# A LoRA and prompt-pooling kernel: row 0 loaded alone, register loads spread, six early rows, and POOL taking part of the odd rows' rests

**Profile.** How to read it: one execution, slowest core, us unless ns; L and a number is a source line. 1 busy time by engine, 2 the same in 40 slices (tenths; PEclk the granted TensorE clock), 3 DMA queues, 4 the chain that set the end, 5 groups by cost and what they waited for, 6 DMA issues and landing times.

```text
span 116.3 us, 2490 instructions
## 1 busy us (share of the span) xinstructions
PE 102.6 (88%) x606; PEld 81.6 (70%) x606; DVE 99.3 (85%) x244; ACT 81.5 (70%) x168; POOL 28.8 (25%) x84
## 2 busy tenths in 40 slices
PE   7939999999999999993999989999899989989930
PEld 2718788996989778881587666777687767767820
DVE  5724999999778899999839999968999999999980
ACT  1966755687699999984172877878878889885300
POOL 6736852235766682100030210000000000000000
PEclk9999999999999999999589999999999999999995
DMA  3999999999999999920002406413445253345463
GB/s 89 256 312 379 385 377 383 377 376 379 377 375 377 369 386 374 322 71 0 6 0 93 180 21 252 177 51 144 183 180 182 88 206 144 130 168 186 180 229 135
DMA packets 16104, 25.87 MB, mean 223 GB/s; under 512 B 1256, under 2 KB 10024, under 8 KB 16090
## 3 DMA queue, kind: packets, MB, share of 16 engines
q1 hardware_dynamic: 15912, 25.44, 61.6%
q10 hardware_dynamic: 178, 0.27, 0.8%
HBM read 17.25 MB, written 8.39 MB: 220 GB/s over the span
## 4 chain that ended last, share of the span: by engine, by line
DVE 42%; PE 32%; issue 11%; DMA 6%; ACT 5%; SPq 1%; DVEq 0%
DVE o L819 18%; PE psum L418 13%; DVE yl L773 10%; PE psum L493 8%; DMA xT<-in_x_t 6%; DVE x L722 5%; PE psum L427 4%; DVE tT L711 3%; PE psum L436 3%; ACT yh L616 2%; PE psum L468 2%; PE psum L472 2%; DVE rz L847 2%; ACT tT L582 2%; ACT tanh L589 1%
## 5 line engine op out<-in xcount | busy, mean ns | idle before, releaser
L493 PE MATMUL psum<-yh,q 128*128 128x258 f32 x128 | 34.9, 304 | 3.8 <-DVE o L819 3.3
L418 PE MATMUL psum<-xT,wsel 128*128 128x256 f32 x128 | 30.6, 382 | 1.9 <-DMA xT<-in_x_t 1.9
L493 PE MATMUL psum<-yl,q 128*128 128x258 f32 x128 | 32.1, 282 | 0.0
L493 PEld LDWEIGHTS psum<-yh,q 128*128 128x128 f32 x128 | 24.3, 190 | 8.7 <-issue 8.3
L624 ACT ACTIVATE q<-psum 128x512 fp32r<-128x512 f32 x32 | 19.1, 597 | 14.7 <-PE psum L472 14.6
L773 DVE SCALAR_TENSOR_TENSOR yl<-x,g_col,yh 128x258 fp32r<-128x258 f32 x64 | 29.3, 483 | 0.1
L616 ACT ACTIVATE yh<-x,g_col 128x258 fp32r<-128x258 f32 x64 | 28.9, 501 | 0.2
L418 PEld LDWEIGHTS psum<-xT,wsel 128*128 128x128 f32 x128 | 24.0, 190 | 5.6 <-DMA xT<-in_x_t 2.4
L819 DVE SCALAR_TENSOR_TENSOR o<-psum,rz,x 128x256 f32<-128x256 f32 x64 | 27.1, 481 | 0.5 <-DVE rz L830 0.3
L493 PEld LDWEIGHTS psum<-yl,q 128*128 128x128 f32 x128 | 24.4, 191 | 0.0
L351 POOL COPY wsel<-wall 128x256 f32 x32 | 13.0, 416 | 15.6 <-PE psum L418 12.6
(11 more groups left out here) (96 smaller groups left out, 72.6 us busy)
## 6 DMA issues: line engine op xcount, KB each, us to landing
xT<-in_x_t SPq DMA_DIRECT2D x16, 512.0 KB, 8.1
x<-in_x_n SPq DMA_DIRECT2D x16, 512.0 KB, 9.5
out<-o SPq DMA_DIRECT2D x31, 256.0 KB, 2.0
out<-o SPq DMA_DIRECT2D x2, 128.0 KB, 2.1
o<-in_b_nat ACTq DMA_DIRECT2D x1, 200.0 KB
w_in<-in_w_pack SPq DMA_DIRECT2D x1, 196.5 KB, 2.5
n_arg<-n_part SPq DMA_DIRECT2D x8, 4.0 KB
m_arg<-m_part SPq DMA_DIRECT2D x8, 4.0 KB
```

Of the source, the lines that this page charges most:

```text
L418: last = nc.tensor.matmul(proj_ps[b // 2 % 2][:, b % 2 * S:(b % 2 + 1) * S], wsel[:, b % V, c, :], xT[:, b % RING, c, :], start=(c == 0), ...
L493: last = nc.tensor.matmul(pool_ps[SLOTS[b]][:, j, 0:DZ], q[:, b % V, s, j * P:(j + 1) * P], part_y[:, b % VY, s, :], start=(s + k == 0), s ...
```

**Old kernel.**

| | us |
|---|---|
| runs shown (3) | 120.59 median; 117.92, 120.59, 247.92 |
| profiled execution | 118.1 |
| its span, first to last instruction | 116.3 |
| busy: PE, DVE, ACT, POOL | 102.6, 99.3, 81.5, 28.8 |
| mean granted TensorE clock | 0.973 |

**Task.**

```python
x = x + einsum('bsr,bdr->bsd', einsum('bsd,brd->bsr', x, lora_A[lang]), lora_B[lang]) + lang_embed[lang][:, None]
scores = einsum('bsa,a->bs', tanh(x @ W1 + b1), v)
mask   = l <= j  (type 0),   l >= j  (type 1),   l != j  (type 2)
p      = softmax(where(mask, scores[:, None, :], -1e30), axis=-1)
x = x + einsum('bjl,bld->bjd', p, x) / sum(mask, axis=-1)[..., None]
```

**Change tried.**

- R0, the first row that is put out in pairs, is 6 instead of 10 (so twelve pairs, rows 6 to 29, and three slots from row 6 on).
- The number of rows whose yh and yl are made during the steps is NE = 6 instead of 8. Rows 6 and 7 follow: yh in ACT's output loop at b = 0 and 1, yl in DVE's at b = 2 and 3.
- ON_POOL is (7, 9, 11) instead of (11, 13, 15, 17).
- SP loads rows 0 and 1 of xT each by itself; b_nat is loaded by SP right behind them and no longer by ACT's queue.
- POOL reads two languages before the first selection instead of four; its memsets of x1's tails, `forbidden` and `rounds` stand behind the fourth selection; ACT waits for them at step 5 instead of before step 0.
- PE multiplies the embeddings by W1 behind row 0's projection; in its place stands one warm-up product. DVE's copy to biasL stands behind both adds to `wall`.
- In steps 12 to 15 PE loads one register more per step (the languages of rows 30, 31 and the types of rows 0, 1), so that none stand between step 15 and the last expansions; two warm-up products on bank 6 stand there.
- In a pair the outputs come straight after the reciprocal, the second half of row b+4's rest after them.
- For odd rows from 11 on POOL makes the second half of the rest with two instructions: half_y = x1 * g, then half_y - yh. It starts after the reciprocal of the pair five rows earlier; `pool_rows` waits for it. half_y lies in xT's first buffer.

```diff
-    R0 = 10
+    R0 = 6
+    NE = 6
-    ON_POOL = (11, 13, 15, 17)
+    ON_POOL = (7, 9, 11)
...
+        half_y = xT[:, 0, :, :].rearrange("p c n -> p (c n)")[:, 0:DZ]
...
+        def pool_half(b):
+            return R0 + LEAD < b < B and (b - R0 - LEAD) % 2 == 1
...
             sp.dma_start(ids_i[:], ids).then_inc(ids_loaded, 16)
-            load_xT(0, 2)
+            sp.dma_start(xT[:, 0, :, :], x_t[:, 0, :, :]).then_inc(xT_first, 16)
+            load_xT(1, 1)
+            sp.dma_start(b_in, b_nat).then_inc(b_loaded, 16)
             load_xT(2, 2)
...
             pool.wait_ge(ids_loaded, 16)
-            first = [language(b) for b in range(V)]
+            first = [language(b) for b in range(2)]
             pool.wait_ge(wall_ready, 3)
             for b in range(B):
-                select(b, first[b] if b < V else language(b))
+                select(b, first[b] if b < 2 else language(b))
                 if b == 3:
+                    nc.gpsimd.memset(x1[:, 0:B // 2, :, D:DZ], 1.0)
...
+            def half(b, k):
+                n = pool_halves(b)
+                pool.wait_ge(r_ready, k)
+                if n == 0:
+                    pool.wait_ge(projected, B)
+                    pool.wait_ge(g_ready, 2)
+                else:
+                    pool.wait_ge(half_ready, n)
+                nc.gpsimd.tensor_scalar(half_y, x1[:, b, 1, :], g_col[:, 1, 1, local(b):local(b) + 1], None, ALU.mult
+                                        ).then_inc(half_whole, 1)
+                pool.wait_ge(half_whole, n + 1)
+                pool.wait_ge(yh_ready, b + 1)
+                pool.wait_ge(pooled, b - VY + 1)
+                nc.gpsimd.tensor_tensor(yl[:, b % VY, 1, :], half_y, yh[:, b % VY, 1, :].bitcast(fp32), ALU.subtract
+                                        ).then_inc(half_ready, 1)
+
+            for b in range(R0, B - 2, 2):
+                if pool_half(b + LEAD + 1):
+                    half(b + LEAD + 1, R0 + 1 + (b - R0) // 2)
...
             def pool_rows(b):
                 pe.wait_ge(q_ready, b + 1)
                 pe.wait_ge(yl_ready, b + 1)
+                if pool_half(b):
+                    pe.wait_ge(half_ready, pool_halves(b) + 1)
...
                     project(b)
+                    if p == 0 and b == 0:
+                        for c in range(ND):
+                            last = nc.tensor.matmul(bank[1][:, 0:A], embT[:, c, :], w1[:, c, :], start=(c == 0), stop=(c == ND - 1))
+                        last.then_inc(bias_mm, 1)
                     if p >= 1:
                         langs.append(language(b - 2))
+                    if p >= NP - 4 and b % 2 == 0:
+                        of_step = p - NP + 4
+                        later.append(language(B - 2 + of_step) if of_step < 2 else kind_of(of_step - 2))
...
-            langs = [language(B - 2), language(B - 1)]
-            kinds = [kind_of(0), kind_of(1)]
+            langs, kinds = later[0:2], later[2:4]
+            pe.wait_ge(g_ready, 1)
+            keep_warm(2, 6)
             expand(B - 2, langs[0])
...
-                if EARLY_STEP <= p < EARLY_STEP + FIRST[1]:
+                if EARLY_STEP <= p < EARLY_STEP + NE:
                     high_y(p - EARLY_STEP)
...
+                if b < FIRST[1] - NE:
+                    high_y(NE + b)
...
             def low_y(b, s):
-                if b >= B:
+                if b >= B or pool_half(b) and s == 1:
                     return
...
                 nc.vector.reciprocal(rz[:], zc[:]).then_inc(r_ready, 1)
-                low_y(b + LEAD, 1)
                 divide(b, k)
                 divide(b + 1, k)
+                low_y(b + LEAD, 1)
                 for s in range(NS):
                     low_y(b + LEAD + 1, s)
...
+                if b in (2, 3):
+                    for s in range(NS):
+                        low_y(NE + b - 2, s)
```

More of the change, by code:

```diff
@@ L212, in lora_prompt_pool_kernel @@
         yl_ready = sem("yl_ready")
+        half_whole = sem("half_whole")
+        half_ready = sem("half_ready")
         pooled = sem("pooled")
@@ L225, in local, with pool_halves @@
             return b - FIRST[group(b)]
+        def pool_half(b):
+            return R0 + LEAD < b < B and (b - R0 - LEAD) % 2 == 1
+        def pool_halves(b):
+            return len([a for a in range(b) if pool_half(a)])
         def on_pool(b):
@@ L381, in _ @@
             pool.wait_ge(ids_loaded, 16)
-            first = [language(b) for b in range(V)]
+            first = [language(b) for b in range(2)]
             pool.wait_ge(wall_ready, 3)
             for b in range(B):
-                select(b, first[b] if b < V else language(b))
+                select(b, first[b] if b < 2 else language(b))
                 if b == 3:
+                    nc.gpsimd.memset(x1[:, 0:B // 2, :, D:DZ], 1.0)
+                    nc.gpsimd.memset(x1[:, B // 2:B, :, D:DZ], 1.0).then_inc(tails_ready, 1)
+                    for t, value in ((0, 1.0), (1, 0.0), (2, 2.0)):
+                        nc.gpsimd.memset(forbidden[:, t:t + 1], value)
+                    nc.gpsimd.memset(rounds[:, 0:1], ROUND)
+                    nc.gpsimd.memset(rounds[:, 1:2], -ROUND).then_inc(tails_ready, 1)
                     nc.gpsimd.affine_select(out=identb[:], in_=ones[:], compare_op=ALU.is_equal, fill=0.0, base=0,
@@ L410, in project @@
             def project(b):
-                if b % 2 == 0:
+                if b == 0:
+                    pe.wait_ge(xT_first, 16)
+                elif b == 1 or b % 2 == 0:
                     pe.wait_ge(xT_loaded[b // 2 % (RING // 2)], 16 * (b // RING + 1))
@@ L437, in score, with keep_warm @@
                                  start=(k == 0), stop=(k == SIZE[g] // 2 - 1)).then_inc(scored, 2)
-            def keep_warm(n):
+            def keep_warm(n, of=7):
                 for _ in range(n):
-                    nc.tensor.matmul(bank[7][:, :], nc.const_aps.tensor(1.0, (P, P), bf16),
+                    nc.tensor.matmul(bank[of][:, :], nc.const_aps.tensor(1.0, (P, P), bf16),
                                      nc.const_aps.tensor(1.0, (P, NS * S), bf16), start=True, stop=True)
@@ L501, in _ @@
             last.then_inc(G_done, 1)
-            for c in range(ND):
-                last = nc.tensor.matmul(bank[1][:, 0:A], embT[:, c, :], w1[:, c, :], start=(c == 0), stop=(c == ND - 1))
-            last.then_inc(bias_mm, 1)
+            keep_warm(1)
             pe.wait_ge(a_loaded, 16)
@@ L511, in _ @@
             keep_warm(2)
-            kinds = []
+            later = []
             for p in range(NP):
@@ L554, in _ @@
             act.dma_start(biasL[L:L + 1, F0:F0 + A], b1).then_inc(b1_loaded, 16)
-            act.dma_start(b_in, b_nat).then_inc(b_loaded, 16)
             act.wait_ge(consts, 1)
@@ L635, in _ @@
                 if p == 5:
+                    act.wait_ge(tails_ready, 3)
                     whole(0)
@@ L651, in _ @@
                     grow(0)
-                if p == NP - 1:
-                    for k in range(p - EARLY_STEP + 1, FIRST[1]):
-                        high_y(k)
             powers(0)
@@ L692, in _ @@
             nc.vector.tensor_scalar(hot[0:L, :, :], ids_f[:], part[0:L, :], None, ALU.is_equal)
-            dve.wait_ge(bias_mm, 1)
-            nc.vector.tensor_copy(biasL[0:L, F0:F0 + A], bank[1][0:L, 0:A]).then_inc(bias_in, 1)
             for c in range(ND):
@@ L700, in _ @@
                                         w1[:, c:c + 1, :].to_broadcast([P, L, A]), ALU.add).then_inc(wall_ready, 1)
+            dve.wait_ge(bias_mm, 1)
+            nc.vector.tensor_copy(biasL[0:L, F0:F0 + A], bank[1][0:L, 0:A]).then_inc(bias_in, 1)
             dve.wait_ge(signs_ready, 1)
@@ L792, in _ @@
                     fraction(0, 0)
+                low_t(p)
+                if p == 5:
                     fraction(0, 1)
-                low_t(p)
                 if p >= 1:
@@ L809, in _ @@
             add_lora(NP - 1)
-            for k in range(NP - EARLY_STEP - 1, FIRST[1]):
-                for s in range(NS):
-                    low_y(k, s)
             def divide(b, k):
```

12 lines of the change are left out of this document (3 added, 9 removed).

**Estimate beforehand.** A relay of stages with different owners: DVE paces later steps and output rows, register loads and a low clock hold the bridge. -3.15 (steps and bridge) - 1.4 (pairs) = -4.6 from 118.1: 113.5 us, range 111.5 to 117.0.

**Outcome.** The kernel now needs 3.5% less time.

| | before | after |
|---|---|---|
| median, us | 119.28 (4 runs, 117.92 to 247.92) | 114.40 (4 runs, 113.47 to 114.72) |
| profiled execution, its span | 118.1, 116.3 | 114.72, 113.0 |
| busy: PE, DVE, ACT, POOL | 102.6, 99.3, 81.5, 28.8 | 103.9, 97.2, 80.7, 46.7 |

The ratio is 0.965 with a 95% interval of 0.955 to 0.975. In the three later series the kernel before took 117.61, 118.14 and 117.83 us, and the changed kernel 114.36 in the last of them. The forecast was 113.5, between 111.5 and 117.0.

A forecast was written before the change was run, and what follows sets the result against it.

The forecast's parts named there:

- the likeliest case: Whole kernel: the forecast itself, 113.5 us, given a chance of 0.64; faster in all was given 0.75.
- Pairs and rows 0 to 5: Output rows, zc of row 0 to reciprocal of pair 28: 47.9 us instead of 49.3, -1.4, with pairs at 3.07.
- the rival of slow pairs: Output pairs: another link takes back what the rest gave, 2.4 us back, 115.9 us; chance 0.13.
- Collision (rival): Output pairs: POOL's subtraction lies on DVE's rests, up to 0.66 a pair, +7.3, 120.8 us; chance 0.10.
- Bridge: Last low part of t to zc of row 0: loads gone, 2.4 GHz kept; -1.75, or -3.15 with the steps.
- Steps: Steps 1 to 15: DVE at 2.76 a step, last low part of t at 52.3 instead of 53.76, -1.4.
- The bound in which the extra loads hold PE up: Steps 12 to 15: third register load holds PE 0.3 each, so the steps gain only -0.9.
- Start: Up to the first expansion: projection about 1.3 earlier but no gain; taken as 0, ends -0.6 and +0.6.
- the second runner: Start: b_nat, hB, rB and wallB allow the first expansion only at 12.44; b_nat estimated 0 to 0.6 later.
- the forecast's lower end: Start: first expansion earlier, end of -0.6, with 0.4 earlier if b_nat comes no later.
- Tail: Behind the reciprocal of pair 28 to the span's end: unchanged, 0.

The follow-up runs named there:

- experiment 5: Changed kernel without POOL's half of the rest, outputs still straight behind the reciprocal: 119.85 us, ratio 1.014 to the kernel before.
- experiment 6: Changed kernel with POOL's half kept but the old order, one rest between reciprocal and outputs: 115.18 us, ratio 0.977.
- experiment 4: Changed kernel with yh and rests of rows 6 and 7 made in the bridge instead of in the output rows: 112.71 us, ratio 0.956.
- experiment 7: Changed kernel with POOL's half held until both rows of the pair are out, to lie beside DVE's rests: 114.58 us, ratio 0.970.
- experiment 8: Changed kernel with four register loads back in the bridge, without the two warm-up products and their wait: 115.86 us, ratio 0.982.
- experiment 3: Changed kernel with the register loads moved in steps 12 to 15 put behind the scores, one per row: 114.31 us, ratio 0.973.
- experiment 10: Changed kernel with rests of rows 6 and 7 in the bridge and the moved register loads behind the scores, together: 112.08 us, ratio 0.955.

**Why the prediction was right, and where it was off.**

The time came within 0.9 us of the forecast and inside the range, and the verdict (faster, by 3.5%) is that of the likeliest case. The span fell by 3.30 where the sum had 4.55. The start missed by 1.09, the steps and the bridge by 0.34 and 0.45, and 0.63 in the tail, which the sum did not have, paid part of it back: that is luck. By its steps:

*Pairs and rows 0 to 5: right, for the reason given.* zc of row 0 to pair 6 was put at 13.9 and took 13.96; a pair at 3.07 and took (106.23 - 72.50) / 11 = 3.07, zc to zc; the whole stretch at 47.9 and took 47.88. That the rest in front of the outputs hid a hand-over, which the new order lays bare (0.22 + 0.40 in place of 0.46, so +0.16), is confirmed by experiment 5 (+0.13 with the order alone); that PE is close behind DVE, by experiment 6. The prediction had summed both edits in DVE's queue and held PE's loop against the sum, and that is why the rival of slow pairs did not come. That rows 2 and 3 would pay for the rests of rows 6 and 7 is right as well; that the bridge had room for them, in a row that the prediction shows (2.19), was overlooked, and it is worth 1.6 (experiment 4).

*Collision (rival): did not come.* The room of 0.2 to 0.4 was not there, since POOL's multiply took 0.94 instead of 0.5. But the 0.15 in which its subtraction lies on a rest cost that rest nothing, and the multiply laid wholly on the rests costs 0.04 a pair (experiment 7). The long rests on which the rival was built are single ones beside other work of POOL. In the kernel before, the one beside the subtraction of the running maxima (41.2 to 41.9) took 600 ns, and the one of 612, at 42.1, lay beside POOL's copies to `wsel`. In the changed kernel the longest, 621 ns at 65.1, lies beside POOL's cast and subtraction of the maxima, and so it is in experiments 5 to 8 (617 to 618). Where an overlap was caught it thus cost a rest up to 0.14, and not 0.66 a pair.

*Bridge: right in kind, 0.45 short.* The wait for the register loads went, the granted clock was 1.00, and exponential to zc took 1.92 (forecast 0.65 + 1.25). The forecast lost 0.2 on the hand-over from DVE's add to the argument (0.19 in PE's row) and 0.2 on the argument itself (0.64, put at 0.43). Of the 1.30 that the bridge gained in these two profiles, the expansion's shorter wait behind the low part gives 0.42 (0.57 to 0.15), and the stretch from expansion to zc, at the upper level, 0.88 (4.80 to 3.92). The clock is thus the larger part here; in an execution whose clock does not fall it gives nothing. That the halved pause is what kept the clock up, as the prediction argued, is not shown: experiment 8 kept it with the whole pause.

*Steps: right in kind, 0.34 short.* The layout of DVE's queue held: step 8 to the last low part was put at 19.2 and took 53.79 - 34.35 = 19.44, the rest of it in the last step (2.10 instead of 1.86), where ACT's rounding comes 0.17 late. The bound in which the extra loads hold PE up did not come (experiment 3).

*Start: the term that was mis-sized.* It was put at 0 with ends of -0.6 and +0.6; it measured +1.09. The chain of b_nat, hB and wallB was taken as the second runner, and in this profile it did not decide: hB started at 7.64 as before, and wallB was ready before t. What decided is a resource that the prediction took as settled by one profile of before: PE's level in the first 10 us. Where the level was high, the chain decided as the prediction had it. DVE then waits for ACT's work on b_nat before wallB, and the first expansion follows the start of wallB by 2.24 to 2.25 us; the lines are from experiment 3 and, the last two, from experiment 7:

```profile
9.65 1.28 DVE L746 SCALAR_TENSOR_TENSOR wallB<-hB,sign,o 50x1024 fp32r<-50x1024 f32 x1 [0.70 <-ACT o L613]
...
10.33 1.28 DVE L747 SCALAR_TENSOR_TENSOR wallB<-hB,sign,o 50x1024 fp32r<-50x1024 f32 x1 [1.46 <-ACT o L614]
...
12.58 0.73 PE L463 MATMUL psum<-wallB,tT 128*128 x4 [0.86 <-DVE tT L753]
```

There hB started at 7.35, 7.29 and 7.11 in experiments 3, 6 and 10, and the forecast's lower end came true (-0.54, -0.61 and -0.78); in experiment 7 b_nat landed later (hB at 8.04), and it was +0.14.

*Tail: taken as unchanged, and 0.63 shorter.* DVE's part from the last reciprocal of a pair to its last output is 0.24 shorter (the last output of before waited 0.27 for its reciprocal's hand-over), and what follows DVE's end is 2.35 instead of 2.74. The second was in none of the edits; why the last store lands earlier (1.8 instead of 2.1 us after its issue) was not tried. It lands in 1.8 in every later profile but that of experiment 5 (2.3), whose tail has the same instructions.

**What to carry to other kernels.**

When the edits of one change touch two loops that run nearly at the same pace, price them together and apart: taking work off the bound alone, or shortening the other loop alone, gave less than half of the gain or a loss, and both together far more than the sum of the two. When work is moved to make room, look for the place where its engine idles; here DVE's idle time in the bridge stood in the rows of before (2.19) and was still there after the change (1.68). And one profile is one draw of a start that has two outcomes: repeat it before a term of 1 us is read from it.

**What the runs showed of the hardware that was not expected.**

PE's level at the start is not shown by the granted clock: in every window of the first 10 us that column reads 1.00, while the fold products took 2.05 us in some executions and 1.10 in others with the same start. The duration of a matmul whose durations at both levels are known tells the level where the column does not.

Where the lower level did not end near 4 us, it lasted through the first projection, until 9 or 10 us (an estimate from the projection's durations, 1.41 to 1.94 for four products, against 1.10 at the upper level), though PE was idle in between for no more than a few tenths (0.17 and 0.33 in the profile after). Only with eight warm-up products did it end at about 6. The Trainium skill (TensorE: Matmul & The Clock Gate, "What's actually happening") says that the moment of the rise is not tied to the kernel's start and so varies from run to run. The runs agree that it varies, but with six warm-up products the two outcomes lie some 5 to 6 us apart. What picks one of them was not found.

POOL's product of 128 x 258 by a column takes 0.94 us beside DVE's outputs, longer than its two-tensor subtraction of the same shape, 0.64; beside DVE's rests it takes 1.35, and 1.08 in experiment 6, where it lies beside one rest. The rests beside it keep 0.48, but for one in each pair, 0.55.
